# Exponentials of the feed-forward stage as powers of e on GpSimd (POOL) instead of Exp on ScalarE (ACT)

## The edit

In the feed-forward stage alone the Exp of each recurrence step becomes three instructions: ACT writes the exponents (an Identity with the same scale and shift) into `expo`, POOL replaces them by e to their power (a tensor_tensor of the operation pow, with a broadcast column of e as the base), and DVE sums the row, as Exp's accumulated sum is gone. The router's Exp of 128x16 logits moves from ACT to POOL in the same way, placed in POOL's queue at 0.8 of a batch's recurrence parts. In the first part of the program the steps of the other four pairs keep ACT's Exp.

```
--- before.py
+++ after.py
@@ -1,6 +1,7 @@
 from contextlib import ExitStack
 
 import concourse.bass as bass
+import math
 import numpy as np
 from concourse import mybir
 
@@ -97,6 +98,7 @@
 FIRST_STEPS = parts_in(0.0, TILE_0_END)
 LOAD_PART = 0.25
 BATCH = 2
+ROUTE_PART = 0.8
 BESIDE = 24
 EPS = 1e-5
 
@@ -178,6 +180,8 @@
         self.shift_ok = two("shift_ok")
         self.hexp_ok = two("hexp_ok")
         self.einv_ok = two("einv_ok")
+        self.power_ok = two("power_ok")
+        self.esum_ok = two("esum_ok")
 
     @staticmethod
     def chains(dram, x, g, t, n):
@@ -321,7 +325,28 @@
             dve.tensor_reduce(self.minus_max[g][:], self.sums[g][:, t % 2, :], AX_X, ALU.max, negate=True)\
                 .then_inc(self.max_ok[g], 1)
 
-    def on_dve(self, dve, x, parts):
+    def exponent(self, act, x, t, g):
+
+        total, inverse = self.sums[g][:, t % 2, :], self.einv[g][:, t % 2:t % 2 + 1]
+        act.wait_ge(self.max_ok[g], (S - 1) * x + t + 1)
+        act.activation(self.shift[g][:], self.minus_max[g][:], ACT.Identity, scale=inverse)\
+            .then_inc(self.shift_ok[g], 1)
+        act.wait_ge(self.shift_ok[g], (S - 1) * x + t + 1)
+        act.activation(self.expo[g][:], total, ACT.Identity, bias=self.shift[g][:], scale=inverse)\
+            .then_inc(self.power_ok[g], 1)
+
+    def exponential(self, pool, t, g, base):
+
+        pool.wait_ge(self.power_ok[g], t)
+        pool.tensor_tensor(self.expo[g][:], base.to_broadcast([P, D]), self.expo[g][:], ALU.pow)\
+            .then_inc(self.hexp_ok[g], 1)
+
+    def exponential_sum(self, dve, x, t, g):
+
+        dve.wait_ge(self.hexp_ok[g], (S - 1) * x + t)
+        dve.tensor_reduce(self.esum[g][:], self.expo[g][:], AX_X, ALU.add).then_inc(self.esum_ok[g], 1)
+
+    def on_dve(self, dve, x, parts, base=None):
         for kind, t, g in parts:
             if kind == KEY:
                 if t == 0:
@@ -330,11 +355,15 @@
                 if not by_pool(t):
                     self.key_products(dve, x, t, g)
             elif kind == SCORE:
+                if base is not None and t:
+                    self.exponential_sum(dve, x, t, g)
                 self.key_scores(dve, x, t, g)
             elif kind == VALUE:
                 if not by_pool(t):
                     self.value_products(dve, x, t, g)
                 if t:
+                    if base is not None:
+                        dve.wait_ge(self.esum_ok[g], t)
                     self.inverse(dve, x, t, g)
             else:
                 self.state(dve, x, t, g)
@@ -366,12 +395,14 @@
         self.scaled_column(act, g, t, columns(t) - 1, self.Z[g][:, t % STATE_FIRST, :], self.esum[g][:])\
             .then_inc(self.zrow_ok[g], 1)
 
-    def next_state(self, act, x, t, g):
+    def next_state(self, act, x, t, g, base):
 
         total, inverse = self.sums[g][:, t % 2, :], self.einv[g][:, t % 2:t % 2 + 1]
         if t:
             act.wait_ge(self.einv_ok[g], (S - 1) * x + t)
-        if t < S - 1:
+        if t < S - 1 and base is not None:
+            self.exponent(act, x, t, g)
+        elif t < S - 1:
             act.wait_ge(self.max_ok[g], (S - 1) * x + t + 1)
             act.activation(self.shift[g][:], self.minus_max[g][:], ACT.Identity, scale=inverse)\
                 .then_inc(self.shift_ok[g], 1)
@@ -382,18 +413,22 @@
             act.wait_ge(self.sum_ok[g], S * (x + 1))
         act.activation(self.Z[g][:, t % STATE_FIRST, :], total, ACT.Identity, scale=inverse).then_inc(self.h_ok[g], 1)
 
-    def on_act(self, act, x, parts):
+    def on_act(self, act, x, parts, base=None):
         for kind, t, g in parts:
             if kind == KEY and state_form(t):
                 self.state_columns(act, x, t, g)
             elif kind == VALUE:
+                if base is not None and t:
+                    act.wait_ge(self.esum_ok[g], t)
                 self.last_columns(act, x, t, g)
             elif kind == STATE:
-                self.next_state(act, x, t, g)
-
-    def on_pool(self, pool, x, parts):
+                self.next_state(act, x, t, g, base)
+
+    def on_pool(self, pool, x, parts, base=None):
 
         for kind, t, g in parts:
+            if kind == KEY and t and base is not None:
+                self.exponential(pool, t, g, base)
             if kind == KEY and state_form(t):
                 if tail(t) == 1:
                     pool.wait_ge(self.octave_in[g][LEVELS.index(t)], 64 * (x + 1))
@@ -1341,6 +1376,7 @@
         w2 = sb("w2", [P, EXPERTS, FC, IN])
         b2 = sb("b2", [EXPERTS, IN])
         minus_half = sb("minus_half", [P, B])
+        euler = sb("euler", [P, 1])
         hs = sb("hs", [P, B, HD])
         hsT = sb("hsT", [P, 2, HD // P, P])
         res = sb("res", [P, B, IN])
@@ -1607,17 +1643,11 @@
                     act.wait_ge(up_full, EXPERTS * FC * (j - 1))
                 act.copy(x2T[par][:], tp[0][:, 0:T]).then_inc(x2T_ok, 1)
 
-            def exp_logits(j):
-                act.wait_ge(router, ROUTER * j + 3)
-                act.activation(lexp[:].rearrange("p k e -> p (k e)"), logit[:].rearrange("p k e -> p (k e)"),
-                               ACT.Exp).then_inc(lexp_ok, 1)
-
             def prologue():
                 for k in range(B):
                     copy_hsT(0, k)
                 copy_x2T(0, 0)
-                exp_logits(0)
-                recurrence.on_act(act, PAIRS - 1, FIRST_STEPS)
+                recurrence.on_act(act, PAIRS - 1, FIRST_STEPS, euler[:])
                 act.wait_ge(weights_in[1], 16 * 3)
 
             def body(i, par, follows, beside):
@@ -1633,16 +1663,14 @@
                         act.activation(hid[e % 2][:, f, :], up_half(n), ACT.Gelu, bias=b1[:, n:n + 1])\
                             .then_inc(hid_ok, 1)
                         if beside:
-                            recurrence.on_act(act, PAIRS - 1, beside_batch(i, (n - AHEAD) / 40, (n - AHEAD + 1) / 40))
-                        if follows and n == 36:
-                            exp_logits(i + 1)
+                            recurrence.on_act(act, PAIRS - 1, beside_batch(i, (n - AHEAD) / 40, (n - AHEAD + 1) / 40), euler[:])
                     if follows:
                         if e < B:
                             copy_hsT(i + 1, e)
                         if e == 7:
                             copy_x2T(i + 1, 1 - par)
                 if beside and i == BESIDE - 1:
-                    recurrence.on_act(act, PAIRS - 1, beside_batch(i, 1 - AHEAD / 40, 1.0))
+                    recurrence.on_act(act, PAIRS - 1, beside_batch(i, 1 - AHEAD / 40, 1.0), euler[:])
 
             act.wait_ge(weights_in[0], 16 * 5)
             schedule(act, prologue, body)
@@ -1653,16 +1681,30 @@
                 pool.wait_ge(vareps_ok, j + 1)
                 pool.tensor_tensor(rstd[:], vareps[:], minus_half[:], ALU.pow).then_inc(rstd_ok, 1)
 
+            def exp_logits(j):
+                pool.wait_ge(router, ROUTER * j + 3)
+                pool.tensor_tensor(lexp[:], euler[:].unsqueeze(2).to_broadcast([P, B, NE]), logit[:], ALU.pow)\
+                    .then_inc(lexp_ok, 1)
+
+            def prologue():
+                rstd_of(0)
+                exp_logits(0)
+                recurrence.on_pool(pool, PAIRS - 1, FIRST_STEPS, euler[:])
+
             def body(i, par, follows, beside):
                 if beside:
-                    recurrence.on_pool(pool, PAIRS - 1, beside_batch(i, 0.0, 0.30))
+                    recurrence.on_pool(pool, PAIRS - 1, beside_batch(i, 0.0, 0.30), euler[:])
                 if follows:
                     rstd_of(i + 1)
                 if beside:
-                    recurrence.on_pool(pool, PAIRS - 1, beside_batch(i, 0.30, 1.0))
-
-            pool.wait_ge(consts_ok, 3)
-            schedule(pool, lambda: rstd_of(0), body)
+                    recurrence.on_pool(pool, PAIRS - 1, beside_batch(i, 0.30, ROUTE_PART), euler[:])
+                if follows:
+                    exp_logits(i + 1)
+                if beside:
+                    recurrence.on_pool(pool, PAIRS - 1, beside_batch(i, ROUTE_PART, 1.0), euler[:])
+
+            pool.wait_ge(consts_ok, 4)
+            schedule(pool, prologue, body)
 
         @block.vector
         def _(dve):
@@ -1720,7 +1762,7 @@
                 normalise(0, 0)
                 route(0)
                 choose(0, 0)
-                recurrence.on_dve(dve, PAIRS - 1, FIRST_STEPS)
+                recurrence.on_dve(dve, PAIRS - 1, FIRST_STEPS, euler[:])
 
             def body(i, par, follows, beside):
                 for e in range(EXPERTS):
@@ -1739,7 +1781,7 @@
                     if e == 5:
                         add_bias(i, par)
                     if beside:
-                        recurrence.on_dve(dve, PAIRS - 1, beside_batch(i, (e + DVE_LEAD) / 10 if i or e else 0.0, (e + 1 + DVE_LEAD) / 10))
```

(4 more changed lines are left out.)

## The program it belongs to

```
def rec_step(carry, inp):                       # 64 steps, one after the other
    R, h = carry
    zt, kt, vt, bt = inp
    qh = jax.nn.softmax(h, axis=-1)             # over 64 elements
    v_old = jnp.einsum('bhij,bhj->bhi', R, kt)
    R = R + (bt * (vt - v_old))[..., :, None] * kt[..., None, :]
    h = zt + jnp.einsum('bhij,bhj->bhi', R, qh)
    return ((R, h), h)
...
hs = jax.nn.gelu(jnp.einsum('td,nfd->ntf', t, sw1) + sb1[:, None, :], approximate=False)
shared = jnp.einsum('ntf,ndf->td', hs, sw2) + sb2.sum(axis=0)
logits = t @ gate_w.T + gate_b
probs = jax.nn.softmax(logits, axis=-1)         # over 8 experts
top_v, top_i = jax.lax.top_k(probs, K)
cw = jnp.zeros_like(probs).at[jnp.arange(T)[:, None], top_i].add(top_v)
hr = jax.nn.gelu(jnp.einsum('td,efd->etf', t, rw1) + rb1[:, None, :], approximate=False)
oe = jnp.einsum('etf,edf->etd', hr, rw2) + rb2[:, None, :]
routed = jnp.einsum('etd,te->td', oe, cw)
return (shared + routed).reshape(b, s, d)
```

## Baseline

| | before |
|---|---|
| time, median of 3 runs | 7416.83 us (7404.03 to 7418.18) |
| the profiled execution: its time, its span | 7415.29 us, 7413.1 us |
| PE busy | 5931.8 us (80%) |
| ACT busy | 4590.6 us (62%) |
| DVE busy | 4391.6 us (59%) |
| POOL busy | 4139.8 us (56%) |
| first and last Gelu (L1633) start | 5212.2, 7406.4 us |
| last POOL product of the recurrence starts | 6683.0 us |

### Profiler output for the unedited kernel

How to read it: one execution, slowest core, us unless ns; L and a number is a source line. 1 busy time by engine, 2 the same in 40 slices (tenths; PEclk the granted TensorE clock), 3 DMA queues, 4 the chain that set the end, 5 groups by cost and what they waited for, 6 DMA issues and landing times. The chain is left out here.

```text
span 7413.1 us, 270100 instructions
## 1 busy us (share of the span) xinstructions
PE 5931.8 (80%) x110960; PEld 5236.9 (71%) x110960; DVE 4391.6 (59%) x8175; ACT 4590.6 (62%) x12584; POOL 4139.8 (56%) x1564
## 2 busy tenths in 40 slices
PE   8898878787788787788777887785678777778999
PEld 6777767666677666677666776675577666668888
DVE  3222277777677776677777676775456665673222
ACT  4444466666666666666666666665777676764444
POOL 0000059888488888488888488885356555550000
PEclk9999989899899998899888998887889888889999
DMA  2222332232322322322231422224101011000000
GB/s 43 50 42 44 60 99 53 58 71 71 104 51 45 96 70 41 107 51 68 68 71 32 116 51 66 69 65 124 38 19 42 14 45 45 16 14 20 17 17 11
DMA packets 778799, 404.41 MB, mean 55 GB/s; under 512 B 687242, under 2 KB 728468, under 8 KB 772116
## 3 DMA queue, kind: packets, MB, share of 16 engines
q1 hardware_dynamic: 777620, 387.35, 21.8%
HBM read 188.07 MB, written 178.19 MB: 49 GB/s over the span
## 5 line engine op out<-in xcount | busy, mean ns | idle before, releaser
L317 DVE TENSOR_REDUCE sums<-prod 128x64 f32<-128x4288 f32 (+31 forms) x640 | 1950.9, 3048 | 864.6 <-issue 596.0
L290 POOL TENSOR_TENSOR prod<-KU,expo 128x3840 f32<-128x3840 f32 x160 | 1154.8, 7217 | 0.0
L290 POOL TENSOR_TENSOR prod<-SA,expo 128x3840 f32<-128x3840 f32 x160 | 1153.5, 7209 | 0.0
L1589 PE MATMUL ffn_dn<-ffn_w,ffn_hid 128*128 128x128 f32 x6400 | 881.2, 297 | 238.0 <-ACT ffn_hid L1633 232.2
L1589 PEld LDWEIGHTS ffn_dn<-ffn_w,ffn_hid 128*128 128x128 f32 x6400 | 861.5, 211 | 285.5 <-ACT ffn_hid L1633 227.8
L1633 ACT ACTIVATE ffn_hid<-ffn_up,ffn_b 128x256 f32<-128x256 f32 x1600 | 663.1, 474 | 591.8 <-PE ffn_up L1578 588.3
L275 POOL TENSOR_TENSOR prod<-KU,expo 128x576 f32<-128x576 f32 (+11 forms) x240 | 708.5, 2966 | 544.8 <-ACT expo L379 544.3
L765 PE MATMUL xps<-X,PQ 64*64 64x64 f32 x20480 | 893.1, 230 | 130.9 <-ACT PQ L1132 90.4
L792 PE MATMUL ring<-PQ 64*64 64x64 f32 x20480 | 901.5, 228 | 101.6 <-ACT kqT L1117 72.4
L765 PEld LDWEIGHTS xps<-X,PQ 64*64 64x64 f32 x20480 | 780.6, 145 | 219.0 <-issue 218.5
L1578 PE MATMUL ffn_up<-ffn_x2T,ffn_w 128*128 128x256 f32 x3200 | 837.3, 406 | 57.5 <-ACT ffn_hid L1633 55.8
(11 more groups left out here) (126 smaller groups left out, 10639.1 us busy)
## 6 DMA issues: line engine op xcount, KB each, us to landing
s_scratch<-level SPq DMA_DIRECT2D x640, 128.0 KB, 2.7
SA<-s_scratch SPq DMA_DIRECT2D x20, 2048.0 KB, 14.7
KU<-s_scratch SPq DMA_DIRECT2D x20, 2048.0 KB, 9.7
rk_scratch<-soft SPq DMA_DIRECT2D x160, 128.0 KB, 2.6
rkrow<-soft SPq DMA_DIRECT2D x80, 256.0 KB, 2.4
u_scratch<-X SPq DMA_DIRECT2D x160, 128.0 KB, 2.7
z_scratch<-zrow SPq DMA_DIRECT2D x160, 128.0 KB, 2.7
h_scratch<-Z SPq DMA_DIRECT2D x80, 256.0 KB, 3.1
```

What stands on the lines that cost most here:

```text
L290: pool.tensor_tensor(self.value_columns(g, t, m, D), self.state_of(g, t)[:, m:D, :], self.expo[g][:, m:D].unsqueeze(2).to_broadcast([P, D ...
L317: dve.tensor_reduce(self.sums[g][:, t % 2, :], self.value_columns(g, t, 0, columns(t)).rearrange("p s d -> p d s"), AX_X, ALU.add).then_in ...
L1589: last = pe.matmul(dn[e % 2][:, k * IN:(k + 1) * IN], hid[e % 2][:, f, k * P:(k + 1) * P], w2[:, e, f, :], start=(f == 0), stop=(f == FC - 1))
```

## A guess before measuring

Beside the last recurrence pair a DVE, ACT, POOL relay was the bound, with POOL setting the pace after the change. 7417 us plus 230, 330, 95 and 60 gave about 8130, lowered to 8100; range 7380 to 8400.

## Measured

Run time went up by 9.7%.

The changed kernel takes 8124.74 us (median; 8110.88 to 8131.42) against 7410.43 us before in the same comparison. The ratio is 1.0968, with a 95% interval of 1.0954 to 1.0982: it is 9.7% slower. The forecast was 8100 us.

The account below looks back on a forecast made before the run.

Parts of the forecast that it names:

- the batches after the recurrence: Feed-forward after the last recurrence pair: PE 95% busy, so removing the table loads was forecast to change 0 us.
- the price taken from a slope: POOL's power: 0.139 us a column carried on from one and two columns, giving 9.3 us for 64 columns.
- the two cases that were weighed: POOL's power for 64 columns: 9.3 us by the slope, about 8100 us; or 1 to 2 us, about 7280.
- The other: Rival price on POOL: 64 columns take 1 to 2 us, ACT freed of 376 us, about 7280 us; faster 0.22.
- steps 8 to 63: Last recurrence pair: POOL sets the pace, +330 us for steps 8 to 31 and +230 for 32 to 63.
- the router's powers: Router's 16-column powers on POOL: 24 x 2.6 us, +60; a little taken off for those falling into gaps.
- the 386.6 and 176.0 us: Beside the last recurrence pair: POOL's waits for ACT's Exp, given with 6200 to 6500 us, where no engine is full.
- the prologue: Seven powered steps before step 8: 18.7 us each against about 5, +95 us.

## Looking back

### Why the forecast was right in direction and size, and which steps missed

**The main cause: POOL's queue became full.** A power of 64 columns takes 10.52 us on POOL. 126 of them are 1326 us of new work for an engine that, beside the recurrence, had been busy for about half of the time. In steps 32 to 63 POOL was then busy for 1204 of 1210 us, and the stretch of 1213.0 us (37.9 a step, against 30.2 before) is the sum of its queue: 63 powers (663 us), 64 pairs of products (509), and the router's and the norm's powers (54); the records overlap by some 13 us at their edges. The strongest evidence is the run with ACT's Exp kept and a power nobody reads added behind each step's products: 7992 us, ratio 1.0785. It lost 578 us, four fifths of the whole loss, without a single engine waiting for the power itself. With the same three-instruction form but a subtraction of 0.29 us in the power's place, which leaves the exponential out, the kernel took 7251 us, 2.2% less than before the change. So nothing but the length of this one operation makes the change slow.

**The power's place in the relay counts too, up to step 31.** The relay is the round that each group makes in each step: products with the exponentials, sums on DVE, exponents on ACT, the power on POOL. The run with the unread power stays 132 us under the changed kernel. Its stretches were 147.4 us up to the first product of step 8, 803.2 in steps 8 to 31, 1158.8 in steps 32 to 63 and 720.6 after the last product, against 201.7, 880.0, 1213.0 and 668.5. Of the 54 us of the first stretch 31 are POOL standing idle until ACT hands it the next exponents, and 11 the power of step 8 ahead of that step's first product. Of the 77 us of the second 52 are such idle time (97 us in the changed kernel, 45 in that run). The router's powers, which that run does not have, are the rest of the second (23 us) and most of the third (43.5 of 54 us). In the batches after the recurrence that run, which keeps the table loads, is 52 us slower. With the power in one group and the 0.29 us subtraction in the other (7585 us) the same shows from the other side: up to step 31 one power costs half of what two cost, from step 32 on only 62 us of 300.

**Right, but 12% small: the price taken from a slope.** The forecast had two prices of the power in the profile, 0.55 us for one column and 0.69 for two, and carried the 0.139 us a column on to 64. That gave 9.3 us, 30 times the product's 0.32 us for the same shape. It measured 10.52: the term was 12% too small, as the slope is 0.158 us, but of the two cases that were weighed it was the right one. The other, a power of 1 to 2 us for 64 columns, had been priced at 7280 us; the run with the cheap operation, 7251 us with 0.29 us in its place, is in line with that.

On this point the Trainium skill ("GPSIMD Engine Reference", section 3.1) states about 2.6 cycles an element for a two-input tensor_tensor on this engine, and 4497 ns for an addition of 2048 elements, which is 2.2 ns each. The products of this trace are a little under that (3840 columns in 7.2 us, 1.9 ns each). The power, an instruction of the same name, costs 158 ns a column, 80 times as much, so the operation and not the instruction's name has to be priced.

**Right in the mechanism, in the size by luck: steps 8 to 63.** The forecast let POOL set the pace and had +330 us for steps 8 to 31, +230 for steps 32 to 63, and 60 for the router's powers: 620 in all. The traces show +372 and +248, 620 in all, with the router's powers among them. The equality is luck. The longer power (1.2 us more, two a step) added some 135 us. Against that, POOL had no gaps in steps 32 to 63, where the forecast allowed 2.4 us a step (77 us). In steps 8 to 31 the gaps were there as allowed (4 us a step), but the products took 10.5 us a step and not 11.5 (24 us), and the step before the change had been 21.2 us and not 20 (29 us).

One reading behind it was wrong: the 386.6 and 176.0 us that POOL waited for ACT's Exp were set beside the busy times of 6200 to 6500 us, but they are the sums of 5300 to 6600 us, 43% of that stretch. The conclusion, that no engine was full there, holds by the busy times alone.

**Missed: the prologue.** In the seven powered steps before step 8 the forecast let one group's power cover the rest of the other's step, so that a step would take two powers and no more, 18.7 us: +95 us. It was +155. The timeline of the changed kernel shows why:

```profile
5158.91 21.00 POOL L341 TENSOR_TENSOR expo<-ffn_euler,expo 128x64 f32<-128x64 f32 x2 [5.78 <-ACT expo L335]
5182.86 21.00 POOL L341 TENSOR_TENSOR expo<-ffn_euler,expo 128x64 f32<-128x64 f32 x2 [2.95 <-ACT expo L335]
5207.30 21.00 POOL L341 TENSOR_TENSOR expo<-ffn_euler,expo 128x64 f32<-128x64 f32 x2 [3.43 <-ACT expo L335]
```

In steps 1 to 7 both powers run back to back and then POOL waits 3 to 6 us. DVE's queue holds the second group's products, which need its power, ahead of the first group's scores, so the first group's next step does not start until the second's power has come out: a step is 21 us and the rest of the step behind it, not the two side by side. Of the 60 us missed, these waits are 31, the longer powers 16, and 11 are the power of step 8 itself, which stands ahead of that step's first product.

**Missed: the batches after the recurrence.** The forecast took them for bound by PE (95% busy; the trace before has 557 of 600 us, 93%) and put the removed table loads at nothing there. They went from 44.3 to 40.6 us a batch, 62 us over the stretch, and with the router's exponential alone moved to POOL the whole kernel took 7346 us, ratio 0.9914, 57 of those 69 us from there. Before, two table loads of 1.28 us stood between two Gelus in each batch; PE waited 2.1 us behind them and then ran 16 matmuls in 2.86 instead of 1.95 us and eight more in 2.79 instead of 1.89, at a granted clock of 0.68 after 1.00; over these batches the mean granted clock was 0.97, against 1.00 after the change. PE was not busy for 43 of 600 us there, and 30 of those were this wait.

The Trainium skill ("ScalarE: Activation LUTs", What ACT_TABLE_LOAD costs) gives 1283 ns for the load and about 2.66 us for a whole switch with a drain. The trace agrees with the first figure and not with the second: the Exp starts 1.29 us after the start of its load (6832.43 to 6833.72), and the Gelu 1.29 us after the start of the load back.

**The sum was close in part by luck.** The terms of the forecast added up to +715 us, and about 30 were taken off for the router's powers; the measured difference is 714. The 60 us missing in the prologue and the 62 us not seen in the batches after the recurrence cancel.

**Why the freed ACT helped so little.** ACT did 398 us less work. What that is worth shows only with the cheap operation: 163 us for the whole form (the router's exponential alone gave 69), against the 874 us that the power costs.

### What to carry to other kernels

Before an operation is moved to an idle engine, price it on that engine by its slope, from the smallest shapes that the profile has; two short instructions of one and two columns were enough here to foresee 9.3 us where 10.5 came. Then add the new work to that engine's queue in each stage: gaps take up work until the queue is full, and work that stands inside a chain of engines handing on to each other is paid even before that. And a pair of table loads in a stage that looks bound by the matmul engine is worth a look at the wait behind it, for the small exponential (16 columns, 2.9 us, nobody near it on POOL) was the part of this change that paid.

### What the runs showed of the hardware that had not been expected

- The power on POOL costs 0.158 us for each further column of 128 partitions (0.70 us for 2, 2.90 for 16, 10.52 for 64). Two sets of values made no difference: with every exponent at -0.5 the 126 unread powers had a mean of 10.53 us, with the softmax's own exponents 10.52.
- Some short instructions of DVE are held beside a product on POOL until it ends, and are not held beside the power. In steps 32 to 63 of the changed kernel the addition of a constant to two columns (`ffn_vareps`) started nine times while a product of 3840 columns ran, took 1.06 to 5.73 us, and ended with the product each time (below 6601.01 and 6600.99 us). It started six times while a power ran and took 0.17 us each time, though the power is the longer instruction. The subtraction in `ffn_logit`, with two inputs of 16 columns, shows the same, while the maximum of the same logits (`ffn_lmax`, one input) took 0.17 us beside a product too. It was so before the change (maximum 7.14 us). Why the two operations of POOL differ in this was not tried.

```profile
6427.49 10.52 POOL L341 TENSOR_TENSOR expo<-ffn_euler,expo 128x64 f32<-128x64 f32 x1
...
6436.73 0.17 DVE L1726 TENSOR_SCALAR ffn_vareps<-ffn_meanvar 128x2 f32<-128x2 f32 x1
...
6594.04 6.95 POOL L294 TENSOR_TENSOR prod<-KU,expo 128x3840 f32<-128x3840 f32 x1
6595.80 5.21 DVE L1726 TENSOR_SCALAR ffn_vareps<-ffn_meanvar 128x2 f32<-128x2 f32 x1
```
